# Masked attention without a seam between batches: projection, output product and maxima moved into the groups

**Profiler page.** How to read it: one execution, slowest core, us unless ns; L and a number is a source line. 1 busy time by engine, 2 the same in 40 slices (tenths; PEclk the granted TensorE clock), 3 DMA queues, 4 the chain that set the end, 5 groups by cost and what they waited for, 6 DMA issues and landing times. The chain is left out here.

```text
span 1661.0 us, 22233 instructions
## 1 busy us (share of the span) xinstructions
PE 1398.8 (84%) x8324; PEld 664.8 (40%) x8402; DVE 792.2 (48%) x1278; ACT 723.3 (44%) x1356; POOL 490.8 (30%) x523
## 2 busy tenths in 40 slices
PE   4686686776766688888589999998999999999998
PEld 3353453453442244544212222223444444444443
DVE  6564364463454378775376666652640320320220
ACT  2265465454555477777335556564430220220220
POOL 7211011153544566767322222214540000000000
PEclk9598898898888799999869999998999999999999
DMA  6626535536434201011353444323332001000000
GB/s 163 146 91 158 133 96 154 130 88 148 113 90 122 77 13 39 33 45 46 95 151 108 133 126 133 105 90 114 113 103 70 7 1 49 27 0 25 26 0 26
DMA packets 89285, 140.66 MB, mean 85 GB/s; under 512 B 8265, under 2 KB 47753, under 8 KB 88657
## 3 DMA queue, kind: packets, MB, share of 16 engines
q1 hardware_dynamic: 76384, 114.16, 25.1%
q10 hardware_dynamic: 12800, 25.17, 4.8%
HBM read 105.85 MB, written 33.46 MB: 84 GB/s over the span
## 5 line engine op out<-in xcount | busy, mean ns | idle before, releaser
L849 DVE TENSOR_REDUCE a_negmax<-a_psX 128x4 f32<-128x1024 f32 x128 | 151.6, 1217 | 152.6 <-PE a_psX L1065 152.6
L1647 DVE TENSOR_REDUCE c_negmax<-c_psA 128x1 f32<-128x512 f32 x256 | 165.8, 682 | 89.3 <-PE c_psA L1712 87.9
L1980 PE MATMUL d_psGU<-d_zt_hi,d_w_hi 128*128 128x512 bf16 x502 | 191.6, 382 | 3.0 <-ACT d_silu L1913 2.4
L1980 PE MATMUL d_psGU<-d_zt_lo,d_w_hi 128*128 128x512 bf16 x501 | 191.5, 382 | 2.3 <-DVE d_zt_lo L1932 1.8
L1980 PE MATMUL d_psGU<-d_zt_hi,d_w_lo 128*128 128x512 bf16 x501 | 191.4, 382 | 0.6
L1913 ACT ACTIVATE d_silu<-d_psGU 128x512 f32<-128x512 f32 x64 | 38.2, 596 | 348.9 <-PE d_psGU L1980 348.9
L722 ACT ACTIVATE a_probs<-a_psB 128x512 f32<-128x512 f32 x256 | 138.4, 595 | 117.6 <-PE a_psB L1077 111.7
L1605 ACT ACTIVATE c_probs<-c_psB 128x512 f32<-128x512 f32 x256 | 140.2, 595 | 109.2 <-PE c_psB L1725 109.2
L1943 DVE TENSOR_TENSOR d_h<-d_psGU,d_silu 128x512 f32<-128x512 f32 x64 | 44.2, 691 | 223.7 <-PE d_psGU L1980 223.4
L1065 PE MATMUL a_psX<-a_ks,a_qs 113*128 113x256 bf16 x512 | 82.8, 309 | 75.6 <-DMA a_qs<-q_scr 61.4
L630 POOL TENSOR_SCALAR ternary<-a_tern_stage 128x512 bf16<-128x512 f32 x48 | 91.9, 1928 | 138.5 <-ACT a_tern_stage L710 138.2
(11 more groups left out here) (222 smaller groups left out, 2507.3 us busy)
## 6 DMA issues: line engine op xcount, KB each, us to landing
a_tern_stage<-in_w ACTq DMA_DIRECT2D x32, 768.0 KB, 4.8
d_weight_stage<-in_w_last SPq DMA_DIRECT2D x24, 512.0 KB, 3.9
a_ks<-k_scr SPq DMA_DIRECT2D x8, 768.0 KB
a_qs<-q_scr SPq DMA_DIRECT2D x8, 768.0 KB
c_ks<-k_scr SPq DMA_DIRECT2D x48, 128.0 KB, 2.6
c_qs<-q_scr SPq DMA_DIRECT2D x48, 128.0 KB, 3.0
a_xz<-in_x SPq DMA_DIRECT2D x32, 128.0 KB, 7.3
a_ctx<-in_ctx_t SPq DMA_DIRECT2D x8, 512.0 KB, 8.9
```

The costliest lines, as they stand in the source:

```text
L849: v.tensor_reduce(negm[:, u, :], X[:, 2 * (u % 2):2 * (u % 2) + 2, :].rearrange("p a (j k) -> p (a j) k", k=SEQ), AX.X, ALU.max, negate=Tr ...
L1647: v.tensor_reduce(negm[:, u:u + 1], A[:, u % 2, :], AX.X, ALU.max, negate=True)\
L1980: last = pe.matmul(GU[:, 2 * up + i % 2, :], wgu[wh][:, i, up, k, :], zt[zh][:, k, :], start=(k == 0 and j == 0), stop=(k == DC - 1 and j ...
```

**Starting point.**

| what | before |
|---|---|
| median of 3 runs (lowest to highest) | 1661.04 us (1660.16 to 1663.05) |
| profiled execution, its own time | 1662.86 us |
| its span | 1661.0 us |
| PE, DVE, ACT, POOL busy in the span | 1398.8, 792.2, 723.3, 490.8 us |
| first and last `max_unit` start (line 1065) | 49.7 us and 492.8 us |
| mean granted clock of the span | 0.936 |

**Task.**

```python
x = x + _L0_xattn_ref(_layernorm(x, axis=-1), ctx_2048, mask_SxS2_bc0, mask_BxS2_bk0, ...)  # masked attention
x = x + _L0_ffn_ref(_layernorm(x, axis=-1), ...)        # ternary FFN, weights w1 w2 w3 quantised
x = x + _L1_xattn_ref(_layernorm(x, axis=-1), ctx_2048, ctx_2048, L1_xattn_gamma)
x = x + _L1_ffn_ref(_layernorm(x, axis=-1), ...)        # gated FFN
# masked attention: 32 heads of 16 in 8 groups of 4 that share keys and values
q, k, v = X @ Wq.T + bq, ctx @ Wk.T + bk, ctx @ Wv.T + bv
scores = einsum(q, k) / sqrt(16); scores = where(causal_mask | padding_mask, -inf, scores)
out = softmax(scores) @ v ;  return out @ Wo.T + bo
```

**Modification.**

`project` is taken apart. In batch b, group 0 now transposes the rows of b + 2 and projects keys and values, group 1 projects the queries, group 2 makes the output product of b - 1; the maxima of b + 1 stand in groups 3 to 7 instead of 1 to 7. So a batch's queries and keys are made a whole batch before its maxima, where before its maxima followed the seam at once. Group 7 issues the first scores of batch b + 1. The shifts go to DRAM and back in two halves, the first from group 5, the second from group 0 of the next batch. There is a third buffer of values; the stacked rows are loaded when the scores of the batch two before are done. The sum over the ternary weights moves from the end of batch 3 to groups 0 to 2 of batch 4. Instructions are otherwise the same.

```diff
-    THIRDS = (0, 2, 1, 2, 2, 1, 2, 2)
-    TOTAL_AT = ROUNDS // PIECES - 1
-    MAXES = (0, 2, 2, 2, 2, 2, 3, 3)
+    THIRDS = (0, 2, 4, 1, 2, 1, 2, 0)
+    TOTAL_AT = ROUNDS // PIECES
+    MAXES = (0, 0, 0, 4, 4, 3, 3, 2)
+    HU = MU // 2
...
@@ sync engine @@
+            def key_rows(n):
+                par = n % 2
+                need(sp, s["score_units"], 4 * GROUPS * (n - 1))
                 sp.wait_ge(s["k_out"], (n + 1) * 3 * DMA)
...
             for b in range(BATCH):
+                shift(b, 1)
...
+                if b + 3 < BATCH:
+                    inputs(b + 3)
                 if b + 2 < BATCH:
-                    inputs(b + 2)
+                    keys_out(b + 2)
+                    queries_out(b + 2)
+                if b:
+                    stores(b - 1)
                 need(sp, s["stored"], b * QJ * DMA)
                 for j in range(QJ):
                     sp.dma_start(place(xr, j), rows(x_in, b, j)).then_inc(s["xr_loaded"], DMA)
                 if b + 1 < BATCH:
-                    shift(b + 1)
+                    shift(b + 1, 0)
                 if b + 2 < BATCH:
-                    stack(b + 2)
+                    key_rows(b + 2)
+                    query_rows(b + 2)
...
@@ TensorE @@
             def max_unit(n, u):
                 par, grp = n % 2, u // 2
                 if u == 0:
                     pe.wait_ge(stacked[par], (n // 2 + 1) * 3 * DMA)
...
             def attend(b):
+                n = b + 2 if b + 2 < BATCH else None
                 for g in range(GROUPS):
                     units = list(range(sum(MAXES[:g]), sum(MAXES[:g + 1]))) if b + 1 < BATCH else []
-                    if g + 1 < GROUPS:
-                        score_unit(b, 2 * g + 2, 0)
-                        score_unit(b, 2 * g + 2, 1)
-                    for u in units:
+                    to, h = (b, g + 1) if g + 1 < GROUPS else (b + 1, 0)
+                    if to < BATCH:
+                        scores(to, h, 0)
+                    if g == 0:
+                        if n is not None:
+                            turn_rows(n)
+                        transpose_max(b, 1)
+                    if g == 1 and n is not None:
+                        queries(n, 0)
+                    if g == 2 and b:
+                        out_product(b - 1, 0)
+                    for u in units[:1 if g == 5 else 2]:
                         max_unit(b + 1, u)
+                    if g == 5 and b + 1 < BATCH:
+                        transpose_max(b + 1, 0)
                     if g >= 1:
                         turn(b, g - 1)
+                    elif b:
+                        turn(b - 1, GROUPS - 1)
...
+                    if g == 0 and n is not None:
+                        keys_values(n)
...
+                    if g == 1 and n is not None:
+                        queries(n, 1)
+                    if g == 2 and b:
+                        out_product(b - 1, 1)
+                    for u in units[1 if g == 5 else 2:]:
+                        max_unit(b + 1, u)
                     weigh(b, g)
...
             for b in range(BATCH):
                 attend(b)
-                project(b + 2 if b + 2 < BATCH else None, b + 1 if b + 1 < BATCH else None, b)
```

More of the change, by code:

```diff
@@ L410, in build_masked_attention @@
         q_lo = sb("a_q_lo", [P, DC // 2, QJ, 2, QI], BF16)
-        v1 = [sb(f"a_v{i}", [P, ST, GROUPS, 2 * HD], F32) for i in range(2)]
+        v1 = [sb(f"a_v{i}", [P, ST, GROUPS, 2 * HD], F32) for i in range(3)]
         qs = [front.even_queries, sb("a_qs1", [P, HEADS, SEQ], BF16)]
@@ L500, in stack, with queries_out @@
                 sp.dma_start(io["k_scr"][1].rearrange("p g t -> g p t"), k_lo[:]).then_inc(s["k_out"], DMA)
+            def queries_out(n):
+                for half in range(2):
+                    for done, q, copies in (("q_hi", q_hi, (0, 1)), ("q_lo", q_lo, (2,))):
+                        sp.wait_ge(s[done], 2 * n + half + 1)
+                        for copy in copies:
+                            sp.dma_start(io["q_scr"][copy].rearrange("p g (c n) -> c g p n", c=2)[half],
+                                         q[:, half].rearrange("p j c i -> p (j c i)")).then_inc(s["q_out"], DMA)
+            def key_rows(n):
+                par = n % 2
+                need(sp, s["score_units"], 4 * GROUPS * (n - 1))
                 sp.wait_ge(s["k_out"], (n + 1) * 3 * DMA)
@@ L508, in stack, with query_rows @@
                              .broadcast_to([1, QJ, GROUPS * SEQ])).then_inc(stacked[par], DMA)
[L509 to L514, removed]
+            def query_rows(n):
+                par = n % 2
                 sp.wait_ge(s["q_out"], (n + 1) * 6 * DMA)
@@ L517, in stack, with shift, stores @@
                              io["q_scr"].rearrange("a p g n -> (a p) (g n)")).then_inc(stacked[par], DMA)
[L519 to L525, removed]
+            def shift(m, half):
+                at, columns = 2 * m + half, HU * 2 * SEQ
+                sp.wait_ge(s["mt_copied"], at + 1)
+                need(sp, s["shift_loaded"], at * DMA)
+                rows_of = io["m_scr"][half * 2 * HU:(half + 1) * 2 * HU]
+                sp.dma_start(rows_of, m_t[32 * half:32 * half + 2 * HU]).then_inc(s["mt_out"], DMA)
+                sp.wait_ge(s["mt_out"], (at + 1) * DMA)
+                sp.dma_start(qflat[m % 2][R_SHIFT:R_SHIFT + 2, half * columns:(half + 1) * columns],
+                             rows_of.rearrange("(a n) t -> a (n t)", a=2)).then_inc(s["shift_loaded"], DMA)
+            def stores(b):
+                for j in range(QJ):
+                    sp.wait_ge(s["x_updated"], ST * b + j // (QJ // ST) + 1)
+                    sp.dma_start(rows(x_out, b, j), place(xr, j)).then_inc(s["stored"], DMA)
             inputs(0)
@@ L556, in _ @@
                 if b + 1 < BATCH:
-                    shift(b + 1)
+                    shift(b + 1, 0)
                 if b + 2 < BATCH:
-                    stack(b + 2)
[L560 to L566, removed]
+                    key_rows(b + 2)
+                    query_rows(b + 2)
+            stores(BATCH - 1)
         @block.gpsimd
@@ L599, in _ @@
             inputs(0)
-            for i in range(2):
+            for i in range(3):
                 g.memset(v1[i][:], 1.0).then_inc(s["ident"], 1)
@@ L617, in _ @@
                 for grp in range(GROUPS):
[L618 to L621, removed]
+                    if grp == 4 and b + 3 < BATCH:
+                        inputs(b + 3)
+                    if grp == 7 and b + 3 < BATCH:
+                        scales(b + 3)
                     if grp == 6:
@@ new lines, in copy_max, with turned_high @@
+            def copy_max(m, half):
+                act.wait_ge(s["mt_done"], 2 * m + half + 1)
+                need(act, s["mt_out"], (2 * m + half - 1) * DMA)
+                act.activation(m_t[32 * half:32 * half + 2 * HU], MT, ACT.Copy).then_inc(s["mt_copied"], 1)
+            def turned_high(n):
+                act.wait_ge(s["zt_done"], n + 1)
+                act.activation(zt_hi[:], X[:, 0:2, :].rearrange("p a (c t) -> p (a c) t", t=SEQ), ACT.Copy)\
+                    .then_inc(s["zt_hi"], 1)
@@ new lines, in keys_high, with queries_high @@
+            def keys_high(n):
+                if n == 0:
+                    act.wait_ge(s["c_loaded"], 5 * DMA)
+                act.wait_ge(s["kv_proj"], n + 1)
+                need(act, s["k_out"], n * 3 * DMA)
+                act.activation(k_hi[:], X[:, 2, 0:SEQ], ACT.Identity, bias=keep["bk"][:]).then_inc(s["k_hi"], 1)
+            def queries_high(n, half):
+                need(act, s["q_out"], n * 6 * DMA)
+                act.wait_ge(s["q_proj"], 2 * n + half + 1)
+                for c in range(2):
+                    last = act.activation(q_hi[:, half, :, c, :],
+                                          X[:, half, c * SEQ:(c + 1) * SEQ].rearrange("p (j i) -> p j i", j=QJ),
+                                          ACT.Identity, bias=keep["bq"][:, 2 * half + c:2 * half + c + 1])
+                last.then_inc(s["q_hi"], 1)
@@ L726, in attend @@
             def attend(b):
-                for g in range(1, GROUPS):
+                n = b + 2 if b + 2 < BATCH else None
+                for g in range(GROUPS):
                     behind = thirds(b, g)
[L729 to L733, removed]
+                    to, e = (b, 2 * g + 2) if g + 1 < GROUPS else (b + 1, 0)
+                    if to < BATCH:
+                        exponentials(to, e)
+                    if g == 0:
+                        if n is not None:
+                            turned_high(n)
+                        copy_max(b, 1)
+                    if g == 1:
+                        if b:
+                            out_high(b - 1, DC - 1)
+                        if n is not None:
+                            queries_high(n, 0)
@@ L734, in attend @@
                     if g in (3, 5, 7):
                         out_high(b, (g - 3) // 2)
```

(227 more changed lines are left out.)

248 lines of the change are left out of this document (80 added, 168 removed).

**Effect.** The edit saved 2.3% of the run time.

The changed kernel takes 1622.33 us (median of 4 runs, 1618.98 to 1625.12) against 1660.6 us (median of now 4 runs): a ratio of 0.9766, 95% interval 0.9747 to 0.9785, or 38 us less. The two profiled executions are 42 us apart (spans of 1661.0 and 1619.2 us). All of it lies in the changed stage: the first transpose of the next stage starts at 520.63 us where it started at 563.04 us, and the rest of the profiled execution takes 1098.6 us (1619.2 - 520.63) against 1098.0 us.

What follows compares the result with a forecast made beforehand. TensorE, in-order and longest of the attention stage's engines, sets the pace by its waits; -57 - 10 + 13 is about -54 us, with the ends -58, giving 1603 us, range 1580 to 1630.

Steps and rivals of the forecast that it cites:

- The forecast of -57 us: Attention stage: TensorE's wait at the first maxima for stacked queries coming through DRAM goes away, -57 us.
- the other waits were to give back 10 us: Scores now cover the seam's transposes, evictions and splits, giving back perhaps a third of three other waits, 35 us together: -10 us.
- The added costs, +13 us for fuller groups and short chains: Reductions in five groups instead of seven, and maxima transposed and copied in halves: 2 us a batch, 13 us in all.
- The forecast way to a slower kernel: Maxima packed in groups 3 to 7 hold up scores and exponentials, 10 us a batch: 1668 us; slower 0.04.

Runs made afterwards that it cites:

- all three: Changed kernel with the low half of the output ahead of the first reduction, two ternary pieces in group 2 and row statistics in group 2: 1596.41 us.
- low half first: Changed kernel with VectorE's low half of the output ahead of the group's first reduction in groups 3, 5 and 7: 1606.47 us.
- pieces spread: Changed kernel with two ternary pieces in group 2 in place of four: 1602.87 us.

**Why the time fell, and less than forecast.**

**The main cause: a way through DRAM that other work now covers.** TensorE no longer waits for the stacked queries, which are written to DRAM and read back: 57.2 us in 6 waits before, none after. The forecast of -57 us for this term was right. Moving only the maxima of the old kernel to groups 3 to 7, seam untouched, cut this wait to 15.8 us and gave 1638.89 us, 22 of the 38 us. Holding the reads of queries and keys back in the new kernel until the maxima wanted them brought 103.0 us of that wait and 1720.67 us. Both runs move the time with this wait, in both directions. A better granted clock is not the cause: TensorE's busy time in the stage, from 60 us on, did not fall (351.6 us before, 357.2 us after).

**Taking the seam apart is the second part, not the first.** With the seam whole and the maxima late the time stayed 16 us above the changed kernel's. There 15.8 us of the wait for the queries are left, and the packed maxima wait 30.7 us for the reductions, where the changed kernel has 8.5 us. In the profiled executions all waits of the stage together differ by 7.7 us (107.8 against 100.1) and TensorE's busy time by 6.7 us (363.9 against 357.2). Which part of the restructuring these come from was not tried.

**The step that failed: the other waits were to give back 10 us.** The prediction took the waits for the low half of the output, for the exponentials and for the reductions, 35 us in six batches, and let the scores that now stand between the seam's chains cover a third of them. From 60 to 600 us these three went the other way, from 51.8 to 75.6 us (22.5 + 16.8 + 12.5 against 56.5 + 10.6 + 8.5). Only one of them rose, the wait of the sums' transpose for VectorE's low half of the output, by 34 us; the transpose writes into the PSUM bank that is being evicted there. The prediction looked at TensorE's order and did not read what the new placing puts in front of the eviction in the two other engines' queues: three ternary pieces on ScalarE (group 3 late by 2.44 us), row statistics of 1.7 us on VectorE (group 7 late by 2.53 us), and in groups 5 and 7 a reduction of 1.22 us. Taking these away one at a time gave 1602.87 us (pieces), 1614.3 us (statistics) and 1606.47 us (reduction); all three gave 1596.41 us, below the 1603 us forecast. So this order of work in the two queues costs at least as much as was missing. But the three waits still don't come below those of before (61.6 us with all three edits, 51.8 before): of what the edits give, 8 us are fewer waits of the stage and 13.4 us are matmuls at a higher granted clock (0.92 for 0.89), a term that the prediction did not have.

**The added costs, +13 us for fuller groups and short chains: right in direction, half in size, wrong in one kind.** The wait for reductions was to grow and fell, 12.5 to 8.5 us, probably since TensorE now waits for the eviction first and the reductions finish meanwhile: in the kernels with the low half first, alone and with the other two edits, it is 10.5 and 13.3 us. The chains of the split maxima, their copies and the normalised rows rose from 7.8 to 18.2 us, so that the sum is +6 us.

**A gain that was not seen.** The transpose back (`turn_back`) waited 18.4 us for the divided output before and 0.6 us after. In the stretch that the prediction was worked from, 110 to 490 us, it was the fifth row of the view of waits with 8.4 us; the prediction took only the first four. Without these 17.8 us the measured gain would have been about half, an estimate of 1640 us, above the range of 1580 to 1630 us. That the time fell into the range is in this part luck.

**The forecast way to a slower kernel did not come about.** Packed maxima that hold up scores were to cost 10 us a batch; the waits at reductions and exponentials together fell from 29.3 to 19.1 us. The mechanism exists, though: with the maxima packed in the same groups of the old kernel, seam whole, these two waits rose to 54.6 us, by about 4 us a batch.

**What to carry to other kernels.**

An engine's wait for a transfer can go away entirely once other work of that engine stands in between (57.2 us to none here); how much time that gives shows only in all waits and the busy time together, and a single line that moves the consumer later tells it: with the maxima of the old kernel moved by one line, 41 us less of this wait gave 22 us of time. When work is moved between stages, read the queue of every engine that evicts, not only the one that bounds: work with slack, put ahead of an eviction that shares a bank with the next step, cost the bounding engine 1.1 us (ternary pieces) and 1.2 us (statistics) a batch here. After such a change look for the wait that has grown, and for what stands before its releaser.

**What the runs showed of the hardware.**

The mean granted clock was lower in batches with longer waits. In one batch period with an 18.2 us wait for DMA (reads held back) it was 0.82 on the mean; with one of 10.5 us (the kernel before) 0.92; in the changed kernel, whose longest wait in that period is 2.5 us, 0.97; with all three edits, longest wait 1.4 us, 1.00. The eight matmuls of two maxima right behind the 18.18 us wait took 1.89 us at a granted clock of 0.50, against 1.04 us at 1.00 in the changed kernel's group 3, near the ratio of the two levels, 1.2 and 2.4 GHz. The Trainium skill, "TensorE: Matmul & The Clock Gate", section "HAM oscillation — how this bites in real kernels", describes waits for DMA after which the next work starts at the slow clock; the trace agrees, with 1.89 us for 1.04 us.

What I had not expected is that the clock moves with small waits too: spreading the ternary pieces shortened one batch by 2.35 us; the wait of `turn` fell by 1.1 us, and TensorE's busy time by 1.6 us with the clock going from 0.97 to 1.00. But not every wait of 2.5 us has a slow stretch behind it. In the changed kernel the clock fell to its lower level from about 242 to 246 us, behind the wait of 2.53 us that ended at 241.63 us, and stood at 1.00 in the 4 us behind an equal wait that ended at 189.27 us. With the pieces spread it stood at 1.00 from 178 to 321 us, through three waits of 2.54 us. Which of the short waits cost clock is open.

In the kernel before a read of 768 KB of stacked queries from DRAM took about 9.7 us from its issue to the first matmul that uses it (195.87 to 205.54 us); with 768 KB of keys issued just before, the two took 17 to 18 us (160.90 to 179.05 us). The 16 DMA engines were busy throughout in both stretches, with other transfers too.
